# Writing out the loops over the routed tiles in both expert stages of a language-model tower

### What does this kernel compute?

```python
# layer 0: 8 experts, F = 256, top 2, with biases
hr = einsum('bsd,edf->ebsf', x, rw1) + rb1          # F gate and F up columns
out_e = einsum('ebsf,efd->ebsd', silu(a) * b, rw2) + rb2
routed = einsum('ebsd,bse->bsd', out_e, cw)          # cw: the top-2 weights
# layer 1: 8 experts, F = 1024, top 2, no biases
gu = einsum('th,efh->etf', x, gate_up_w)
expert_out = einsum('etf,ehf->eth', up * gelu(gate), down_w)
out = einsum('eth,te->th', expert_out, combine)
```

### Which lines change?

Every engine runs straight through all 39 tiles in both stages. Waits on semaphores and buffer numbers become constants. The word of expert numbers is still read from SBUF into a register once per four tiles, and the expert's number is still taken from it at run time. What a tile computes and in which order stays.

```diff
@@ steps(), used by SyncE (layer 1), ScalarE, VectorE and TensorE
         for j in range(HEAD):
             body(j, j % 4, number_of(word, j))
-        with engine.Fori(0, (n_tiles - 2 - HEAD) // 4) as r:
-            word = load_word(r + 1)
-            for u in range(HEAD, HEAD + 4):
-                body(4 * r + u, u % 4, number_of(word, u - 4), r, u)
-        word = load_word(N_WORDS - 1)
-        for j in range(n_tiles - 2, n_tiles + LAG):
-            body(j, j % 4, number_of(word, j - 4 * (N_WORDS - 1)))
+        for j in range(HEAD, n_tiles + LAG):
+            g = min((j - 1) // 4, N_WORDS - 1)
+            if j == 4 * g + 1:
+                word = load_word(g)
+            body(j, j % 4, number_of(word, j - 4 * g))
@@ run_loads(), SyncE in layer 0
-            n_loop = (n_tiles - 4 - HEAD) // 4
-            with engine.Fori(0, n_loop) as r:
-                for u in range(HEAD, HEAD + 4):
-                    load(engine, 4 * r + u, u % 4)
-            for j in range(4 * n_loop + HEAD, n_tiles - 4):
+            for j in range(HEAD, n_tiles - 4):
                 load(engine, j, j % 4)
@@ GpSimd
-            n_loop = (n_tiles - 4 - HEAD) // 4
-            with nc.gpsimd.Fori(0, n_loop) as r:
-                for u in range(HEAD, HEAD + 4):
-                    body(4 * r + u, u % 4, layer == 1)
-            for j in range(4 * n_loop + HEAD, n_tiles + LAG):
+            for j in range(HEAD, n_tiles + LAG):
                 body(j, j % 4, layer == 1 and j + 4 < n_tiles)
```

### Where does the old version spend its time?

One profiled execution on the slowest core, in us unless ns is written; L12 is line 12 of the kernel. 1 busy time (PEld: TensorE's weight loads), 2 busy tenths in 40 slices (PEclk: granted clock), 3 DMA queues, 4 the chain that ended last, 5 costly groups with the idle time before them and its releaser, 6 DMA issues. The chain is left out here.

```text
span 1386.5 us, 22059 instructions
## 1 busy us (share of the span) xinstructions
PE 1218.5 (88%) x7532; PEld 741.8 (53%) x7533; DVE 706.9 (51%) x1310; ACT 490.6 (35%) x958; POOL 251.3 (18%) x254
## 2 busy tenths in 40 slices
PE   4989999999999979599954969726999999999996
PEld 2512333323333264355532423516999999999995
DVE  6797888878887065166638587660111111111111
ACT  1516777767777732033321634101111111111110
POOL 5020000000000005522324000030222222222221
PEclk9959999999999979799986989857999999999998
DMA  4644331330300041222233000525766666666661
GB/s 121 188 155 102 68 63 27 47 69 29 41 23 22 21 164 49 97 70 80 85 109 149 0 1 2 217 96 229 234 215 209 212 227 233 211 209 213 228 228 18
DMA packets 58062, 165.15 MB, mean 119 GB/s; under 512 B 8545, under 2 KB 38433, under 8 KB 51715
## 3 DMA queue, kind: packets, MB, share of 16 engines
q1 hardware_dynamic: 46326, 142.89, 31.7%
q0 software_dynamic: 11664, 21.32, 6.8%
HBM read 133.90 MB, written 31.20 MB: 119 GB/s over the span
## 5 line engine op out<-in xcount | busy, mean ns | idle before, releaser
L552 DVE TENSOR_REDUCE NM<-banks 128x1 f32<-128x1024 f32 x256 | 300.4, 1217 | 63.1 <-PE banks L598 62.3
L532 ACT ACTIVATE arena<-banks 128x512 f32<-128x512 f32 x512 | 266.4, 604 | 101.9 <-PE banks L629 99.6
L1434 PE MATMUL banks<-arena 128*128 128x128 f32 x2496 | 287.2, 276 | 1.2 <-DVE arena L1375 1.2
L1434 PEld LDWEIGHTS banks<-arena 128*128 128x128 f32 x2496 | 284.0, 193 | 1.4 <-ACT arena L1327 1.4
L1460 PE MATMUL banks<-arena 128*128 x780 | 182.5, 381 | 2.1 <-DVE arena L1395 1.1
L1375 DVE TENSOR_TENSOR arena<-arena,banks 128x1024 f32<-128x1024 f32 x39 | 47.6, 1221 | 264.8 <-PE banks L1434 264.8
L598 PE MATMUL banks<-arena 96*128 96x512 bf16 x512 | 170.9, 407 | 4.1 <-ACT arena L331 1.1
L629 PE MATMUL banks<-arena 99*128 99x512 bf16 x512 | 154.0, 387 | 4.0 <-issue 2.7
L1460 PEld LDWEIGHTS banks<-arena 128*128 128x128 f32 x780 | 142.1, 190 | 20.7 <-issue 4.0
L638 PE MATMUL banks<-arena 128*32 128x512 f32 x1024 | 146.4, 612 | 0.0
L1327 ACT ACTIVATE arena<-banks 128x256 f32<-128x256 f32 x78 | 29.4, 377 | 291.9 <-PE banks L1415 291.9
(11 more groups left out here) (187 smaller groups left out, 1136.4 us busy)
## 6 DMA issues: line engine op xcount, KB each, us to landing
arena<-in_gu SPq DMA_DIRECT2D x39, 2048.0 KB, 7.7
arena<-qk_parts SPq DMA_DIRECT2D x96, 128.0 KB, 5.0
arena<-in_dn SPq DMA_DIRECT2D x8, 1024.0 KB, 11.7
qk_parts<-arena SPq DMA_DIRECT2D x16, 384.0 KB, 3.1
arena<-rows SPq DMA_DIRECT2D x39, 136.0 KB, 2.1
rows<-const SPq DMA_DIRECT2D x7, 680.0 KB, 3.4
arena<-in_w SPq DMA_DIRECT2D x1, 4608.0 KB, 17.8
arena<-parts SPq DMA_DIRECT2D x8, 512.0 KB, 8.0
```

Of the source, the lines that this page charges most:

```text
L532: nc.scalar.activation(mem.e[:, u % 4, j * N:(j + 1) * N], mem.ps[:, pair_of(unit_mod(s, qb, u)).start + j, :], ACT.Exp).then_inc(exp_done, 1)
L552: nc.vector.tensor_reduce(mem.NM[:, qb, mb:mb + 1], mem.ps[:, pair, :], AX.XY, ALU.max, negate=True).then_inc(ms_free, 1)
L1434: ins = nc.tensor.matmul(at, mem.gu[:, p, k, f * P:(f + 1) * P], xgT[:, p, k, :], start=(k == 0), stop=(k == KD - 1))
```

### What were the times without the change?

| what | value |
|---|---|
| median of three runs | 1390.39 us |
| profiled execution, its own time | 1388.36 us |
| span of the profile | 1386.5 us |
| TensorE matmul busy | 1218.5 us (88%), 7532 instructions |
| first expert stage, first to last matmul of TensorE | about 584 to 714 us |
| second expert stage, the same | about 948 to 1375 us |
| GpSimd / ScalarE / VectorE busy | 18% / 35% / 51% |
| instruction queues q8 and q14 | 43 and 29 packets, 0.70 and 0.24 MB |

### What was predicted before the run?

TensorE was taken as the bound in both expert stages. First stage 5.5 us less 1.1 us for word loads leaves 4.4, taken as 4 us; second stage 0 us: 1390.4 - 4 = 1386.4 us, range 1384.0 to 1390.6 us.

### Did it help?

The edit hardly moved the run time (-0.35%).

The kernel after takes 1383.43 us (median of eight runs, 1380.33 to 1386.44), against 1388.93 us for the kernel before in all its runs beside them (median of eight, 1385.06 to 1390.62). The ratio is 0.9965 with a 95% interval of 0.9949 to 0.998: about 4.9 us faster (0.0035 x 1389), between 2.8 and 7.1 us by the interval; the two medians differ by 5.5 us. The profiled execution took 1384.43 us for a span of 1382.6 us.

A forecast was written before the change was run, and what follows sets the result against it.

The forecast's parts named there:

- The second stage: Second expert stage: TensorE busy all 370.00 us of a 370 us stretch, so writing out its loop gives 0 us.
- The first stage's pace: First expert stage: the loop's 32 tiles go from 3.19 us each towards the straight 3.02 us; 4 us taken as gain.
- Where the time was lost: First expert stage, TensorE's loop end: TensorE idles 0.25 us an iteration that no other engine explains.
- waits on ScalarE and VectorE: First expert stage: some of the loop's lost time may be these waits, which stay; 4.4 us becomes 4 us.
- The word loads: First expert stage: one load per four tiles stays, 0.14 us a time; eight keep 1.1 us of 5.5 us.
- the rival: Both stages: TensorE misses instructions 0.25 us a tile, 64 tiles cost 16 us, 1402 us; slower by over 0.2%: 0.10.

### Why the time was forecast well, and which step of it was wrong

**The outcome and its cause.** The kernel gained 4.9 us (2.8 to 7.1) of 1389 us. The main cause is the loop on VectorE in the first expert stage. In the loop, VectorE started its four tiles 4.01, 3.07, 2.90 and 2.79 us after one another, 12.77 us in all, while TensorE's work takes 4 x 3.02 = 12.08 us. All 32 tiles ran at VectorE's pace: 8 x 0.69 us above 32 x 3.02 us makes 102.2 us, and 102.11 us were measured. Once in four tiles VectorE was idle for 1.38 us while its sequencer counted, branched, loaded the word of expert numbers and computed wait values. Of the 0.99 us that this put it behind TensorE's 3.02 us, it made up only 0.30 us in the three tiles that followed. Written out, the idle time is 0.73 us, the delay 0.35 us, and the next tile, 2.75 us, makes up 0.27 us of it at once, so that TensorE sets the pace again. The 32 tiles fell to 97.12 us. With VectorE alone written out they took 99.06 us, and with every engine but VectorE written out 102.74 us. No run separates the loop end from the register work in the tiles behind it; by the rows the tile with the word load became 0.64 us shorter (4.01 to 3.37 us) and the next one 0.32 us (3.07 to 2.75 us).

**The second stage: right.** The forecast had TensorE as the bound in both stages and put 0 us on the second, because TensorE was busy for all 370.00 us of a 370 us stretch. With the second stage alone written out the ratio was 0.9998 (0.9982 to 1.0014), and its tiles stayed 10.82 us apart. The pace is the better proof: in the first stage TensorE counted as busy for 99% of the 102.11 us, and there VectorE was the bound.

**The first stage's pace: right in size.** It was forecast that the tiles would go from 3.19 us to near the 3.02 us of a straight tile. They went to 3.035 us. The forecast gain was 4 us, the measured one 4.9 us. As a time the forecast of 1386.4 us is less close: the 1383.43 us lie 0.6 us below its range of 1384.0 to 1390.6 us. It started from 1390.39 us, three runs of the kernel before, whose eight runs have a median of 1388.93 us.

**Where the time was lost: wrong, the step that failed.** The forecast read the loop's cost as TensorE's own control code, from 0.25 us of idle time on TensorE at an iteration's end that no other engine explained, and it held that waits on ScalarE and VectorE would stay. A gap of 0.25 us stands in the rows at the end of the first iteration only (614.14 us); over all 32 tiles TensorE's idle time was 1.04 us. With TensorE alone written out the tiles took 102.62 us and the kernel 1389.38 us (ratio 1.0011, 0.9998 to 1.0023): no gain at all. The waits on VectorE were the larger part, and they did not stay, as VectorE's loop went too. TensorE's own loop is worth 2.1 us (99.23 us with all but TensorE written out against 97.12 us) and only after VectorE's is gone. The size came out well since it was taken from the pace of whole tiles, which holds the losses of all engines. That the change also wrote out VectorE, without which none of it comes back, was no part of the reasoning, so the good size is partly luck.

**The word loads: mis-sized.** The forecast kept 1.1 us for eight loads of the word, 0.14 us each on TensorE, and 0.4 us for waits on the other engines. All that is left above the straight pace is 97.12 - 32 x 3.02 = 0.48 us, and 0.31 us of it fell in one tile; what held that tile is not known. TensorE's sequencer now loads a word while the matmuls ahead of it still run (one load began at 625.1 us, inside a product that ran from 623.62 to 625.50 us).

**The cost of longer code: the rival did not come.** The forecast's rival was that TensorE might miss its instructions for 0.25 us a tile, for a time of 1402 us. The instruction queue q8 is TensorE's, as it brought 47 packets instead of 43 with TensorE alone written out in the first stage, and 43 with all but TensorE. After the change it brought 66, and in the second stage 27 instead of 7, yet TensorE idled for none of 370 us there. The Trainium skill, page "Runtime: NRT & Kernel Launch", section "Instruction fetch mechanics", has the sequencer fetch straight code in blocks of 16 KiB at a cost that is mostly hidden; the trace agrees, with 0.38 MB in the 23 more packets and, beside the 20 of them that fell in the second stage, no idle time in its 370 us. The section also says that a taken branch out of the fetched window stops the engine for a fetch. Here q8 brought 7 packets for all eight passes through the second stage's loop, so TensorE's loop did not fetch anew at each branch.

**Other parts of the two profiles.** The first six tiles took 17.14 us before and 15.97 us after, but also 15.86 us with the first stage's loops kept and 17.07 us with VectorE alone written out. The granted clock of that piece was 0.80, 0.88, 0.89 and 0.81 in these four, so the time goes with the moment at which the clock rose, not with the loops. In the kernel before the granted clock was 0.50 (the lower level, 1.2 GHz) from 585 to 588 us, with TensorE busy for 2.85 us of these 3 us, 0.55 in the next 3 us and 1.00 (2.4 GHz) from 591 us on; in the kernel after it was 0.54 from 587.3 to 590.3 us, with TensorE busy for 2.79 us, and 1.00 from then on. Together with a start that was 2.35 us later, this explains why the spans differ by 3.9 us where the 32 tiles differ by 4.99 us: 4.99 + 1.17 - 2.35 = 3.8 us.

### What carries over to other kernels?

Take a loop's cost from the pace of its whole iterations against a straight tile, and then look for it on every engine: list the starts of one operation per tile on each, and try first the engine whose starts jump most. Here that was VectorE with 4.01 us against TensorE's 3.3 us. An engine that is only 62% busy (VectorE, 63.46 of 102.11 us) set the pace by its sequencer: loop end, register load and address arithmetic came in one piece, and its slack was at most 0.23 us a tile (3.02 against 2.79 us). The loop of one engine that stays can take back all that the others would give, so write out one engine alone, and all but one, before the cause is named.

### What did the runs show of the hardware?

VectorE's sequencer took 0.5 us from the count of the loop (641.1 us) to the load behind the branch (641.6 us), although the branch itself is listed with 56 ns, its count with 40 ns and the register work behind it with 74 ns; the remaining 0.3 us stand in no row. The load of a register from SBUF and the arithmetic that takes it apart are listed with 313 and 197 ns. On TensorE the branch is listed with a median of 218 ns (79 to 262), by the rows of the loop's line:

```profile
L1198 PEldq COMPARE_BRANCH  x8: 79/218/262, 612.8 to 702.2; - x8
L1198 DVEq COMPARE_BRANCH  x7: 56/56/72, 615.6 to 692.2; - x7
```

The Trainium skill, page "Advanced Engine Details and Errata", section "Control Flow Timing", puts a compare-and-branch at about 108 ns; the measured ones lie on either side of it, and what counted was neither figure but the 0.5 us around it.

The releaser that the profile names for an idle time need not be what set its length. VectorE's idle 1.38 us were put down to TensorE. With TensorE alone written out, TensorE's product ended about 0.2 us into the idle time instead of 0.7 us, and the idle time was still 1.37 us, again put down to TensorE.
